# Router weights spread over the partitions by DMA instead of a turn of the weighted tokens on TensorE

**Profile.** One profiled execution on the slowest core, in us unless ns is written; L12 is line 12 of the kernel. 1 busy time (PEld: TensorE's weight loads), 2 busy tenths in 40 slices (PEclk: granted clock), 3 DMA queues, 4 the chain that ended last, 5 costly groups with the idle time before them and its releaser, 6 DMA issues.

```text
span 2007.6 us, 53196 instructions
## 1 busy us (share of the span) xinstructions
PE 1696.0 (84%) x15277; PEld 1307.1 (65%) x15277; DVE 1422.8 (71%) x4591; ACT 1165.6 (58%) x3374; POOL 1014.8 (51%) x1504
## 2 busy tenths in 40 slices
PE   3976999980028887689999999999999999999996
PEld 2875888870017776566766777776767776677763
DVE  2787888866891112678888888888888888888762
ACT  2866888860003332346666666666676666666754
POOL 3222333330004443526667776676766677666564
PEclk9997999985558998589999999999999999999999
DMA  5000000000005463111011111011110011110000
GB/s 184 14 20 16 21 22 25 22 23 11 11 13 68 91 81 54 34 21 23 19 20 24 24 24 23 17 23 24 24 24 20 19 24 24 24 21 18 13 5 7
DMA packets 91187, 58.81 MB, mean 29 GB/s; under 512 B 16768, under 2 KB 82688, under 8 KB 91136
## 3 DMA queue, kind: packets, MB, share of 16 engines
q1 hardware_dynamic: 84480, 44.57, 7.6%
q0 software_dynamic: 6656, 13.64, 6.7%
HBM read 44.28 MB, written 13.89 MB: 29 GB/s over the span
## 4 chain that ended last, share of the span: by engine, by line
PE 52%; DVE 16%; ACT 13%; issue 7%; DVEq 4%; DMA 3%; POOL 2%; SPq 1%; ACTq 0%; POOLq 0%
PE psP L1605 13%; PE psO L1447 11%; ACT arena L1339 9%; PE psR L1439 7%; DVE xsT L1095 4%; PE psS L1567 3%; PE psS L1679 3%; PE psS L1431 2%; ACT pT L1236 2%; DVEq L1198 2%; DVE arena L937 2%; PE psR L1577 2%; DMA rows_in<-h_rows,token 2%; PE psO L1577 2%; PE psP L1500 1%
## 5 line engine op out<-in xcount | busy, mean ns | idle before, releaser
L1605 PE MATMUL psP<-w,xsT 128*128 128x384 f16 x3072 | 542.0, 327 | 2.3 <-DVE aoT L1217 1.1
L1605 PEld LDWEIGHTS psP<-w,xsT 128*128 128x128 f16 x3072 | 298.1, 98 | 187.2 <-issue 2.1
L713 POOL TENSOR_TENSOR arena<-arena 128x512 f32<-128x512 f32 x192 | 339.4, 1768 | 35.4 <-POOL arena L713 20.8
L1339 ACT ACTIVATE arena<-psS,rwz 128x128 f32<-128x128 f32 x1024 | 278.8, 402 | 70.3 <-PE psS L1679 64.3
L1447 PE MATMUL psO<-vx,pT 128*64 128x18 f32 x4096 | 241.6, 215 | 1.2 <-ACT pT L1236 1.2
L1447 PEld LDWEIGHTS psO<-vx,pT 128*64 128x64 f32 x4096 | 228.7, 141 | 5.1 <-issue 1.5
L1236 ACT COPY pT<-psR 128x512 f32<-128x512 f32 x256 | 151.8, 593 | 137.2 <-PE psR L1439 136.8
L659 POOL DMA_INDIRECT rows_in<-h_rows,token x80 | 75.7, 946 | 242.2 <-DVE token L1054 144.3
L1439 PE MATMUL psR<-ident,es 128*128 128x128 f32 x1024 | 170.8, 291 | 32.2 <-DVE aoT L1217 17.5
L777 DVE TENSOR_REDUCE mx<-psS 128x16 f32<-128x1024 f32 x128 | 156.8, 1225 | 35.0 <-issue 15.5
L1679 PE MATMUL psS<-wo,aoT 128*128 128x512 f16 x768 | 178.5, 383 | 0.9 <-DVE aoT L1217 0.9
(11 more groups left out here) (300 smaller groups left out, 3277.9 us busy)
## 6 DMA issues: line engine op xcount, KB each, us to landing
ctok<-in_ctx_dram SPq DMA_DIRECT2D x128, 64.0 KB, 1.8
vdup<-in_ctx_dram SPq DMA_DIRECT2D x128, 64.0 KB, 3.0
expert_rows<-rows_out SPq DMA_DIRECT2D x40, 128.0 KB, 1.9
h_rows<-hres SPq DMA_DIRECT2D x32, 128.0 KB, 1.8
arena<-in_L_ffn_W_dram SPq DMA_DIRECT2D x16, 256.0 KB, 4.1
out_dram<-result SPq DMA_DIRECT2D x64, 64.0 KB, 2.3
fetched<-expert_rows,fetch_row POOLq DMA_INDIRECT x128, 3.6
rows_in<-h_rows,token POOLq DMA_INDIRECT x80, 4.1
```

Source lines behind the costliest of these rows:

```text
L713: pool.tensor_tensor(z[:, 0:4, :], z[:, 0:4, :], z[:, 4 * c:4 * c + 4, :], ALU.add).then_inc(z_half, 1)
L1339: w = act.activation(z[:, e, :], psS[:, c, (e % 4) * DM:(e % 4 + 1) * DM], ACT.Copy, scale=rwz[:, off % 2, e:e + 1])
L1605: w = pe.matmul(psP[:, 0:3 * DM], xsT[:, buffer, x_part, e, :], w16[:, w_part, e, :], start=(e == 0 and part == 0), stop=(e == E1 - 1 and ...
```

**Timings so far.**

| what | value |
|---|---|
| median of 3 executions | 2007.7 us (2004.44 to 2008.87) |
| the profiled execution, its own time / its span | 2009.47 / 2007.6 us |
| busy share of the span, PE / DVE / ACT / POOL | 84 / 71 / 58 / 51% |
| share of the chain that ended last, PE / DVE / ACT / issue / DMA | 52 / 16 / 13 / 7 / 3% |
| DVE aoT L1217, once a step, first and last start in the window 1300 to 1400 us | 1304.5 and 1393.3 us, x6 |
| PEclk between 1300 and 1400 us | 1.00 |
| DMA mean over the span | 29 GB/s |

**Task.**

```python
x = x + tanh(g_xattn[0]) * L0_xattn(layernorm(x), ctx)   # dense attention, 16 heads
x = x + tanh(g_ffn[0])   * L0_ffn(layernorm(x))          # 8 experts, top 2, capacity 1280
x = x + tanh(g_xattn[1]) * L1_xattn(layernorm(x), ctx)   # band mask, 16 heads
x = x + tanh(g_ffn[1])   * L1_ffn(layernorm(x))          # the layer that the change is in

# L1_ffn, h = hidden_states (token t, channel c), e one of 16 experts:
rw = gating(h)                                           # softmax over active experts, b t e
q = einsum('btc,ech,bte->bth', h, q_proj, rw)            # k and v in the same way
attn = softmax(causal(q k^T / sqrt(128)))
ao = attn v
out = einsum('bth,ehc,bte->btc', ao, o_proj, rw)
```

**Patch.** The router weights rw of a tile are written to DRAM ordered by expert, in pieces of one number (4 bytes), and read back one step later so that each of the 128 partitions gets the whole row of 16 x 128 weights in xs. There VectorE multiplies them in place with h turned (channels on the partitions), which ScalarE now copies into hres out of the PSUM tile that held the turned h already; GpSimd's copy of h goes away. The 16 transposes of a tile go away. ScalarE and VectorE make the high and the low part from xs in SBUF, at an earlier place of their steps. The lag of this part of the pipeline grows by one step. z and hT get two buffers. At the start of the program the loads are issued in another order: x first, the small ones from two queues, the large weights of L1_ffn in pieces between the loads of the first loop. On GpSimd the copy of the row numbers goes to the start of the step. The diff, cut to its core:

```diff
-E_LAG = 3
-SUM_LAG = 6
+E_LAG = 4
+SUM_LAG = 7
...
+        rw_d = nc.dram_tensor("router_weights", [T, P * E1], F32, kind="Internal").ap()
...
-        xs = part(0, E1, DM)
+        xs = part(0, E1, P)
...
-        z = part(1, E1, DM)
+        z = [part(1 + j, E1, DM) for j in range(2)]
...
-            for dst, src in LOADS:
+            sp.dma_start(xres[:, 0:4, :], x_d[:, 0:4, :]).then_inc(x_in, 16)
+            for dst, src in LOADS[0::2]:
                 sp.dma_start(dst, src).then_inc(loads, 16)
-            sp.dma_start(xres[:, 0:4, :], x_d[:, 0:4, :]).then_inc(x_in, 16)
...
-            for e3, w in enumerate((q_proj, k_proj, v_proj)):
-                sp.dma_start(wqkv[:, :, e3, :], w.rearrange("e c h -> c e h")).then_inc(w32_in, 16)
-            sp.dma_start(wo32, o_proj.rearrange("e h c -> h e c")).then_inc(w32_in, 16)
...
-            for k in range(LATE):
-                for j in range(2):
-                    load_ctx(None, 2 * k + 2 + j)
+            PIECES = [(wqkv[:, e:e + 4, t, :], w.rearrange("e c h -> c e h")[:, e:e + 4])
+                      for e in range(0, E1, 4) for t, w in enumerate((q_proj, k_proj, v_proj))]
+            PIECES.append((wo32, o_proj.rearrange("e h c -> h e c")))
+            for i in range(2 * LATE):
+                load_ctx(None, i + 2)
+                for dst, src in PIECES[2 * i:2 * i + 2]:
+                    sp.dma_start(dst, src).then_inc(w32_in, 16)
...
+            def store_weights(k, off):
+
+                i = number(k, off)
+                after(sp, rw_s, i + 1)
+                sp.sem_inc(seen, 1)
+                with nc.allow_non_contiguous_dma(reason="weights by expert"):
+                    sp.dma_start(weights_row(k, off).rearrange("o (e p) -> (o p) e", e=E1), tile(rw, k, off)).then_inc(rw_out, 16)
+
+            def spread_weights(k, off):
+
+                i = number(k, off)
+                after(sp, rw_out, i * 16 + 16)
+                sp.sem_inc(seen, 1)
+                after(sp, xsT_lo, i * 4)
+                sp.sem_inc(seen, 1)
+                sp.dma_start(xs, weights_row(k, off).rearrange("o (e p) -> o e p", e=E1).broadcast_to([P, E1, P])).then_inc(rw_in, 16)
+
             def step(k, off):
+                if k is not None or 0 <= off - 2 < T:
+                    store_weights(k, off - 2)
                 if k is not None or 0 <= off + 3 < T:
                     load_ctx2(k, off + 3)
-                if k is not None or 0 <= off - 7 < T:
-
-                    after(sp, res_s, number(k, off) - 6)
-                    sp.dma_start(tile(out_d, k, off - 7), result[:, (off - 7) % 2, :]).then_inc(res_out[(off - 7) % 2], 16)
-
-            run_steps(sp, -3, T + 6, -7, 3, step)
+                if k is not None or 0 <= off - 2 < T:
+                    spread_weights(k, off - 2)
+                if k is not None or 0 <= off - SUM_LAG - 1 < T:
+
+                    after(sp, res_s, number(k, off) - SUM_LAG)
+                    sp.dma_start(tile(out_d, k, off - SUM_LAG - 1),
+                                 result[:, (off - SUM_LAG - 1) % 2, :]).then_inc(res_out[(off - SUM_LAG - 1) % 2], 16)
+
+            run_steps(sp, -3, T + SUM_LAG, -SUM_LAG - 1, 3, step)
...
-                if k is not None or 0 <= off < T:
-                    after(pool, h_norm, T + n + 1)
-                    pool.sem_inc(taken, 1)
-                    pool.tensor_copy(tile(hres, k, off), hn[:, :]).then_inc(h_kept, 1)
...
-            def weigh(k, off):
+            def make_shares(k, off):
 
                 i = number(k, off)
-                after(dve, xsT_p, i * 4)
+                after(dve, rw_in, i * 16 + 16)
                 after(dve, h_kept, T + i + 1)
-                dve.tensor_tensor(xs[:, :, :], tile(hres, k, off).unsqueeze(1).broadcast_to([P, E1, DM]),
-                                  tile(rw, k, off).unsqueeze(2).broadcast_to([P, E1, DM]), ALU.mult).then_inc(xs_s, 1)
+                dve.scalar_tensor_tensor(xs, xs, SHARE,
+                                         tile(hres, k, off).unsqueeze(1).broadcast_to([P, E1, P]), ALU.mult, ALU.mult).then_inc(xs_s, 1)
 
             def keep_low_shares(i, buffer, c):
 
                 after(dve, xsT_s, i * 4 + c + 1)
-                dve.scalar_tensor_tensor(xsT[:, buffer, 1, 4 * c:4 * c + 4, :].rearrange("p e t -> p (e t)"), psS[:, c, :], SHARE,
-                                         xsT[:, buffer, 0, 4 * c:4 * c + 4, :].rearrange("p e t -> p (e t)"),
-                                         ALU.mult, ALU.subtract).then_inc(xsT_lo, 1)
+                dve.tensor_tensor(xsT[:, buffer, 1, 4 * c:4 * c + 4, :], xs[:, 4 * c:4 * c + 4, :],
+                                  xsT[:, buffer, 0, 4 * c:4 * c + 4, :], ALU.subtract).then_inc(xsT_lo, 1)
...
+                if has(1 - E_LAG):
+                    for c in range(4):
+                        keep_low_shares(m + 1, (off + 1 - E_LAG) % 2, c)
...
-                if has(1 - E_LAG):
-                    for c in range(4):
-                        keep_low_shares(m + 1, (off + 1 - E_LAG) % 2, c)
+                if has(-1 - E_LAG):
+
+                    after(dve, ao_s, m)
+                    dve.scalar_tensor_tensor(aoT[:, 1, :], psT[:, 0:P], ao_scale[:, 0:1], aoT[:, 0, :],
+                                             ALU.mult, ALU.subtract).then_inc(ao_lo, 1)
...
+            for dst, src in LOADS[1::2]:
+                act.dma_start(dst, src).then_inc(loads, 16)
...
-            def evacuate_shares(i, buffer, c):
-                after(act, xsT_p, i * 4 + c + 1)
+            def keep_high_shares(i, buffer, c):
+                after(act, xs_s, i + 1)
 
                 after(act, qkv_p, i - 1)
-                act.activation(xsT[:, buffer, 0, 4 * c:4 * c + 4, :].rearrange("p e t -> p (e t)"), psS[:, c, :], ACT.Copy,
-                               scale=SHARE).then_inc(xsT_s, 1)
+                act.copy(xsT[:, buffer, 0, 4 * c:4 * c + 4, :], xs[:, 4 * c:4 * c + 4, :]).then_inc(xsT_s, 1)
...
-                    after(act, z_sum, i)
+                    after(act, z_sum, i - 1)
                 for e in range(4 * c, 4 * c + 4):
-                    w = act.activation(z[:, e, :], psS[:, c, (e % 4) * DM:(e % 4 + 1) * DM], ACT.Copy, scale=rwz[:, off % 2, e:e + 1])
+                    w = act.activation(z[off % 2][:, e, :], psS[:, c, (e % 4) * DM:(e % 4 + 1) * DM], ACT.Copy, scale=rwz[:, off % 2, e:e + 1])
...
-                    after(act, lg_p, T + n - 1)
-                    act.copy(hT[:, :], psT[:, 3 * P:4 * P]).then_inc(hT_s, 1)
+                    after(act, lg_p, T + n - 2)
+                    act.copy(hT[:, (off - 1) % 2, :], psT[:, 3 * P:4 * P]).then_inc(hT_s, 1)
+                    act.copy(tile(hres, k, off - 1), psT[:, 3 * P:4 * P]).then_inc(h_kept, 1)
...
+                if has(1 - E_LAG):
+                    for c in range(4):
+                        keep_high_shares(m + 1, (off + 1 - E_LAG) % 2, c)
...
-                if has(1 - E_LAG):
-                    for c in range(2):
-                        evacuate_shares(m + 1, (off + 1 - E_LAG) % 2, c)
...
-                if has(1 - E_LAG):
-                    for c in range(2, 4):
-                        evacuate_shares(m + 1, (off + 1 - E_LAG) % 2, c)
...
-            def turn_shares(i, c):
-
-                after(pe, z_s, upto(4 * (i - 3) + c + 1, 4 * T) if isinstance(i, int) else 4 * (i - 3) + c + 1)
-                for e in range(4 * c, 4 * c + 4):
-                    w = pe.transpose(psS[:, c, (e % 4) * P:(e % 4 + 1) * P], xs[:, e, :], ident[:, :])
-                w.then_inc(xsT_p, 1)
...
-                if has(1 - E_LAG):
-
-                    after(pe, xs_s, m + 2)
-                    turn_shares(m + 1, 0)
-                    turn_shares(m + 1, 1)
                 if has(-1 - E_LAG):
                     after(pe, pr_e, m)
                     pe.transpose(psT[:, 3 * P:4 * P], pr[:, :], ident[:, :]).then_inc(prT_p, 1)
-                if has(1 - E_LAG):
-                    turn_shares(m + 1, 2)
-                    turn_shares(m + 1, 3)
```

More of the change, by code:

```diff
@@ L160, in build @@
         hn = sb("hn", [P, DM])
-        hT = sb("hT", [P, P])
+        hT = sb("hT", [P, 2, P])
         lg = sb("lg", [P, E0])
@@ L377, in build @@
         xsT_lo = sem("xsT_lo")
+        rw_s = sem("rw_s")
+        rw_out = sem("rw_out")
+        rw_in = sem("rw_in")
         xs_s = sem("xs_s")
-        xsT_p = sem("xsT_p")
         xsT_s = sem("xsT_s")
@@ L403, in build @@
                   yrow_sb, *rows_out_s, marked, marks_used, fetch_idx, merged, moe_n, x2_s, squares_s, norm_s, *vdup_s, g_in, g_ex,
-                  xs_s, xsT_p, xsT_s, xsT_lo, qkv_p, qkv_s, qkT_p, qkT_s, sc_p, sc_m, pr_e, rwz_s, prT_p, prT_s, ao_p, ao_s, ao_lo, z_p, z_s,
+                  rw_s, rw_out, rw_in, xs_s, xsT_s, xsT_lo, qkv_p, qkv_s, qkT_p, qkT_s, sc_p, sc_m, pr_e, rwz_s, prT_p, prT_s, ao_p, ao_s, ao_lo, z_p, z_s,
                   z_half, z_sum, res_s, *res_out]
@@ L559, in load_ctx2, with weights_row @@
```

(66 more changed lines are left out.)

**Predicted.** TensorE bounded the last loop at 17.8 us a step, and VectorE was expected to become the bound at 16.4 us. Sum: 2008 - 83 (steps) + 8 (pipeline end) - 3 (start) = 1930 us, range 1880 to 1995 us.

**Effect.** The edit cost 3.5% of the run time.

The changed kernel takes 2077.0 us (median of 4; 2075.01 to 2081.96) against 2007.4 us before: a ratio of 1.0352 with a 95% interval of 1.0331 to 1.0374. It is 70 us slower, where 77 us less was forecast.

What follows compares the result with a forecast made beforehand.

Steps and rivals of the forecast that it cites:

- TensorE loses 2.0 us a step: Last loop: removing 16 transposes takes 2.0 us of TensorE a step, which takes TensorE to about 15.4 us.
- VectorE keeps its work; the low parts get perhaps 0.1 us cheaper each: Last loop, VectorE: product keeps 2048 elements (2498 ns), four low parts keep 512, each perhaps 0.1 us below 683 ns; 0.3 us taken.
- The low parts fill the wait for the heads' values: Last loop, VectorE: low parts placed ahead of the wait before the reciprocal of the head sums fill its 1.1 us a step.
- The store takes about 4 us, the spread about 6 us, and both hide: Router weights' DMA: 2048 pieces about 4 us within half a step, 1 MB spread perhaps 6 us within about 10 us.
- The strongest way to a slower kernel is the spread into the single xs: Rival: product waits for a 14.6 us spread into one buffer; step 21.2 us, time about 2226 us; chance of slower 0.13.
- VectorE becomes the bound at 16.4 us: Last loop: VectorE sets the step at 17.8 - 1.1 - 0.3 = 16.4 us; 1.3 us off each of 64 steps, 83 us.
- The pipeline ends 8 us later, the start gives 3 us: Ends of the program: pipeline ends one short step later, about 8 us; loading x first may give back some 3 us.

**Why the prediction was wrong.**

**The main cause of the 70 us.** The change moved the source of VectorE's low parts from PSUM to SBUF and set them beside GpSimd's sums, which also read SBUF. The four low parts of a step went from 683 to 1043 ns each and the product from 2490 to 2755 ns, together +1.7 us. One wait of VectorE went (-1.08 us), another came (+0.73 us); this adds up to +1.36 us, and the step grew from 17.80 to 19.15 us. With GpSimd's sums cut to a sixteenth of their columns and all else in place, the low parts took 689 ns, the product 2380 ns, and the kernel 2011.5 us instead of 2077.0 us. DMA was not it: with the spread at a sixteenth and the store in pieces of 64 bytes, the low parts took 1033 ns and the step 19.16 us. The same cut of the sums gave the kernel before only some 8 us. Its low parts, with one input in PSUM, never met those sums, but 78 of them between 1100 and 1800 us started while GpSimd was in a 128x128 addition and still took 678 to 693 ns, where the low parts of the changed kernel, from SBUF, took 0.94 us when they started within one. How much the new source and how much the new place cost, no run separates.

The Trainium skill, "GPSIMD Engine Reference", section "Specifications", says that GpSimd's way to SBUF is shared with VectorE and contended by VectorE instructions with two inputs in SBUF; "SBUF — State Buffer", section "Summary: rules for kernel authors", says that the one who comes second is blocked for the other's whole instruction. The first agrees with the numbers just given. The second agrees with the trace of the changed kernel: between 1100 and 1800 us all 112 low parts that started within one of GpSimd's sums ended 0.54 to 0.68 us after the end of that sum, and the 35 others took 680 to 683 ns. It works the other way as well: a sum that started within a product of VectorE took 3.11 us, where its shortest is 1.26 us, and ended 1.13 us after the product.

**"TensorE loses 2.0 us a step."** The transposes went, but TensorE's time did not fall by as much. Its busy time between 1100 and 1800 us is 17.5 us a step before (686.43 of 700 us, steps of 17.80 us) and 17.1 us after (623.42 of 700 us, steps of 19.15 us), at a granted clock of 0.95 and not 1.00. With the sums and the DMA small and one operation put back, the clock was 1.00 again and it was busy 16.0 us a step, against the 15.4 us of the forecast. In the changed kernel it was idle for 11% of the stretch and not the bound.

**"VectorE keeps its work; the low parts get perhaps 0.1 us cheaper each."** This is the step that failed. I took the elements of an operation for its cost and overlooked who else was reading the same memory. The sign was in the trace of the kernel before (shortest, median and longest in ns, over the whole span):

```profile
L1089 DVE TENSOR_TENSOR arena<-hres,rw x64: 2280/2381/3355, 846.9 to 1959.4; 128x2048 f32 x54, 128x2048 f32<-128x2048 f32 x10
L1095 DVE SCALAR_TENSOR_TENSOR xsT<-psS,xsT x256: 672/680/693, 854.5 to 1971.6; 128x512 f16<-128x512 f32 x128
```

The product, with two inputs in SBUF, varies; the low parts from PSUM do not. The term was sized at -0.3 us a step and measured +1.7 us. The forecast was a step shorter by 1.4 us, the step grew by 1.35 us, and of the 2.75 us between the two this term is 2.0 us. (The sum was also loose: four times 0.1 us is 0.4 and not 0.3 us, and 17.8 - 16.4 is 1.4 us where 1.3 us was taken; neither matters beside this.)

**"The low parts fill the wait for the heads' values."** The wait did go: 1.08 us a step. But the low part of ao was moved up too, to a place where it comes before ScalarE's high part of ao is ready, and the low parts no longer stand ahead of it and cover that time. So 0.73 us a step of new wait came back, the other large part of the miss. Putting that one operation back took the wait away but gave only 13 us, for VectorE then met the spread weights and TensorE (0.28 and 0.38 us a step).

**"The store takes about 4 us, the spread about 6 us, and both hide."** The spread landed after 6.1 us, as forecast. The store took a median of 10.9 us in the changed kernel, from its issue until SyncE, which issues it, saw it landed, and 10.65 us in a step of the kernel with small sums and the low part of ao put back, not 4. The forecast took the mean of 29 ns that a packet of before was on record for, with packets of 528 bytes on average. Rows of small packets would not have helped: the 4-byte packets are on record for 12 ns each, and nine tenths of them start within 2.1 to 2.7 us of the issue (36 steps, 1100 to 1800 us). So most of the store's time lies behind the start of its packets, and what fills it no run shows. In the changed kernel the DMA does hide, as VectorE waits for the weights only 1.9 us between 900 and 1950 us. It would not have hidden under the step that I forecast: with the sums small and the low part of ao put back, the kernel took 2029.0 us with the DMA as it is and 1912.7 us with it small. The Trainium skill, "DMA: Bandwidth & Descriptors", section "Specifications", has 512 bytes as the least transfer for the full rate. The trace agrees in direction: 8 KB in pieces of 4 bytes took 10.9 us, where 256 KB stored to `keys` landed after 2.6 us.

**"The strongest way to a slower kernel is the spread into the single xs."** The time went to the side of this rival, but by another cause. The chain is real as a second limit: with the sums small and the low part of ao put back the step was 18.34 us, with 1.0 us of it VectorE's wait for the spread weights. It was not the 21.2 us that I gave it from a load of q_proj that took 14.6 us at the start. (The row of that load prints 0.5 KB; its 1 MB follows from the shape of q_proj.)

**"VectorE becomes the bound at 16.4 us."** Near the truth as a floor: with sums and DMA small and the low part of ao put back, the step was 16.48 us, with nearly no waits of VectorE. The nearness is luck in part: the low parts took 736 ns there and not the 0.6 us that the forecast gave them, and TensorE was busy 97% of the stretch. That kernel leaves work out, so it shows a floor and not a time that the change could reach.

**"The pipeline ends 8 us later, the start gives 3 us."** Filling took 16.2 us more; the start and the layers before gave 9.5 us. The sum of the two was sized at +5 us and was +6.7 us, so the steady steps made the miss: -83 us forecast, +61.0 us measured.

**What to carry to other kernels.**

Before work is moved from PSUM to SBUF on VectorE, look at what GpSimd runs at that time; an operation with two SBUF inputs took half its time more on average here beside GpSimd's sums (1043 against 689 ns with the sums cut), and a wide spread between the shortest and the longest duration of such an operation in the trace of before tells it in advance. An operation that leaves its place also leaves the wait that it covered there, so ask of each moved operation what it hid. And size a DMA by the time from issue to landing of one with pieces as small, not by the time of its packets (12 ns for 4 bytes here, and 10.9 us for 2048 of them on 16 engines), and compare the whole round with the step that you forecast and not with the step that you have.

**What the runs showed of the hardware that was not expected.**

- 2048 pieces of 4 bytes stored into DRAM by one DMA took 10.0 to 11.5 us in the changed kernel, where 256 KB stored to `keys` landed after 2.6 us. The packets themselves are on record for 12 ns each, and nine tenths of them start within the first 2.1 to 2.7 us. What fills the rest is open.
- The spread of 8 KB over 128 partitions (1 MB written) landed after 4.9 to 7.6 us in the changed kernel, and after 12.44 us in a step of the kernel with small sums and the low part of ao put back. Why is open.
- A VectorE operation of 128x512 with two SBUF inputs took 680 to 683 ns when it did not start within one of GpSimd's sums, and otherwise ended 0.54 to 0.68 us after that sum, so up to 1764 ns in all. One with an input in PSUM took 678 to 693 ns though it started within a 128x128 addition of GpSimd.
- TensorE's clock was lower with less work. Between 1100 and 1800 us it was busy 98% in the kernel before and had the upper of its two levels (2.4 GHz, a granted clock of 1.00) all the time; in the changed kernel it was busy 89% and had the lower level (1.2 GHz) for 75 of the 700 us, 0.95 on average; at 97% busy, with sums and DMA small and the low part of ao put back, it was 1.00 again. So part of the 2.0 us a step that the transposes gave back went into slower matmuls.
